# Issuing each group of row DMAs after the preceding group has landed

**Profiler page.** The page is one execution under the profiler, slowest core; times in us unless marked ns, Lnnn a source line. Parts: engine busy times, 40 slices in busy tenths (PEclk is TensorE's granted clock), DMA queues, the critical chain, the costliest instruction groups (busy, mean ns, idle before and its releaser), DMA issues. The chain is left out here.

```text
span 1606.9 us, 22839 instructions
## 1 busy us (share of the span) xinstructions
PE 1265.8 (79%) x6360; PEld 1029.7 (64%) x6360; DVE 1014.2 (63%) x5131; ACT 566.7 (35%) x1505; POOL 912.4 (57%) x876
## 2 busy tenths in 40 slices
PE   4486878788877888878877888886788888787878
PEld 3365667567656666766755766675666667576667
DVE  6566867656676575667756665776566488566433
ACT  1143445323333333333433332333532334253233
POOL 3664556456555555645645655555555565565563
PEclk8698999899988998989989998999889899899999
DMA  4322222123221122222111222211123222111221
GB/s 138 96 76 69 62 72 57 51 57 94 83 53 42 46 65 55 81 83 58 46 41 36 78 73 80 61 47 38 47 55 90 57 72 56 36 34 49 67 79 47
DMA packets 109727, 101.52 MB, mean 63 GB/s; under 512 B 47596, under 2 KB 84588, under 8 KB 109152
## 3 DMA queue, kind: packets, MB, share of 16 engines
q0 software_dynamic: 69120, 57.72, 14.1%
q1 hardware_dynamic: 40048, 42.21, 8.4%
q10 hardware_dynamic: 432, 0.14, 0.0%
HBM read 264.64 MB, written 4.19 MB: 167 GB/s over the span
## 5 line engine op out<-in xcount | busy, mean ns | idle before, releaser
L454 POOL DMA_INDIRECT rows<-in_table,idx x864 | 899.6, 1041 | 672.2 <-PE ps_g L1068 292.3
L1068 PE MATMUL ps_g<-rows,diag 128*128 128x256 f32 x1728 | 469.3, 412 | 114.2 <-ACT diag L885 63.9
L1068 PEld LDWEIGHTS ps_g<-rows,diag 128*128 128x128 f32 x1728 | 341.9, 205 | 212.5 <-issue 94.4
L885 ACT ACTIVATE diag<-consts_sb,w 128x128 f32<-128x128 f32 x864 | 275.2, 389 | 414.2 <-DVE w L712 268.0
L702 DVE CUSTOM_DVE_ANT_0 products<-h,rows 128x256 f32<-128x256 f32 x864 | 345.8, 415 | 35.9 <-remote 24.7
L1032 PE MATMUL ps_sim<-wk_sb,ht_g 128*128 128x512 f32 x216 | 134.9, 778 | 88.4 <-ACT scored L928 30.5
L1032 PEld LDWEIGHTS ps_sim<-wk_sb,ht_g 128*128 128x128 f32 x216 | 50.7, 249 | 152.0 <-issue 132.6
L1044 PE MATMUL ps_u<-ht_g,wu_sb 128*128 128x128 f32 x864 | 110.4, 279 | 20.6 <-issue 14.2
L1054 PE MATMUL ps_g<-wd_sb,mlp_m 128*128 128x256 f32 x432 | 113.0, 403 | 4.7 <-issue 4.4
L1044 PEld LDWEIGHTS ps_u<-ht_g,wu_sb 128*128 128x128 f32 x864 | 103.6, 195 | 20.2 <-issue 13.2
L1044 PE MATMUL ps_a<-ht_g,wg_sb 128*128 128x128 f32 x864 | 108.2, 279 | 0.0
(11 more groups left out here) (139 smaller groups left out, 1459.9 us busy)
## 6 DMA issues: line engine op xcount, KB each, us to landing
up_sb<-in_table SPq DMA_DIRECT2D x48, 512.0 KB
rows<-in_table,idx POOLq DMA_INDIRECT x864
x_sb<-in_x SPq DMA_DIRECT2D x32, 128.0 KB
ctx_sb<-in_ctx SPq DMA_DIRECT2D x32, 128.0 KB
out_y<-o_sb SPq DMA_DIRECT2D x32, 128.0 KB
wg_sb<-in_wg_t SPq DMA_DIRECT2D x1, 1024.0 KB, 8.4
wu_sb<-in_wu_t SPq DMA_DIRECT2D x1, 1024.0 KB, 10.3
wd_sb<-in_wd_t SPq DMA_DIRECT2D x1, 1024.0 KB, 12.3
```

The source lines that it names most:

```text
L454: pool.indirect_dma_start(rows[:, GS * (n % RING) + j, :], None, table, bass.IndirectOffsetOnAxis(ap=idx[:, c.i % 2, GS * g + j:GS * g + j ...
L885: made = act.activation(diag[:, n % DIAGS, j - 1, :] if j else diag_last[:, :], ident, ACT.Copy, scale=w[:, c.i % 2, GS * g + j:GS * g + j ...
L1068: made = pe.matmul(ps_g[:, 0:D], diag[:, n % DIAGS, j - 1, :] if j else diag_last[:, :], up, start=(s == 0), stop=(s == SLOTS))
```

**Old kernel.**

| what | value |
|---|---|
| time, median of 3 runs (lowest to highest) | 1325.01 us (1324.24 to 1325.26) |
| span of the profiled execution | 1606.9 us |
| TensorE matmul busy | 1265.8 us (79%) |
| VectorE busy | 1014.2 us (63%) |
| GpSimd busy | 912.4 us (57%) |
| ScalarE busy | 566.7 us (35%) |
| mean granted TensorE clock | 0.901 |
| software DMA queue (the gathered rows) | 57.72 MB, 69120 packets, 14.1% of 16 engines' span |
| hardware DMA queue (tiles, table, weights) | 42.21 MB, 8.4% |

**Reference program.**

```python
x = x + tanh(g_xattn) * xattn(layernorm(x), ctx, ctx)
hidden = layernorm(x)
# product keys: 8 best of 128 keys on each side, then 8 best of the 64 pairs, per head
all_indices = ix[..., :, None] * NUM_KEYS + iy[..., None, :]
indices = take_along_axis(all_indices, pk)        # [b, t, 4 heads, 8]
down = down_embed[indices]                        # 4096 x 256 table
up = up_embed[indices]
w = einsum('btd,bthkd->bthk', hidden, down)
w = silu(w) * softmax(scores)
experts_states = einsum('bthk,bthkd->btd', w, up)
mlp = silu(hidden @ Wg.T) * (hidden @ Wu.T) @ Wd.T
x = x + tanh(g_ffn) * (mlp + experts_states)
```

**Change tried.** Before it issues group `n`, GpSimd also waits until the four DMAs of group `n - 1` have all raised the semaphore of their place in the ring. It is the same semaphore value on which VectorE waits before the dot products of group `n - 1`. The wait for free rows, the ring of 6 groups and the DMAs are as they were.

```diff
                 for g in range(GROUPS):
                     n = GROUPS * c.i + g
                     need(pool, rows_used, n - RING + 1)
+                    if n > 0:
+                        pool.wait_ge(gathered[(n - 1) % RING], 16 * GS * ((n - 1) // RING + 1))
                     hold(pool, pool_held)
                     for j in range(GS):
                         pool.indirect_dma_start(
```

**Outcome.** The kernel now needs 31.6% more time.

| | kernel before | changed kernel |
|---|---|---|
| time, median of 4 runs (lowest to highest) | 1325.13 us (1324.24 to 1326.18) | 1744.05 us (1737.77 to 1749.39) |
| ratio of the times, 95% interval | | 1.3163 [1.3139, 1.3187] |
| profiled span | 1606.9 us, and 1323.4 us taken again | 1739.2 us |

The change costs 418.9 us. The first profile of the kernel before recorded an execution that was held up and took longer than the timed ones, as three of 13 later executions of that kernel did too (1429 to 1967 us); the unchanged kernel was therefore profiled once more (last experiment), and that profile, of 1323.4 us, is compared here.

A forecast was written before the change was run, and what follows sets the result against it. GpSimd's issuing plus each group's exposed landing was to bound the kernel: 216 groups with 58 us of start and tail give 1613 us at 7.2 us a group, 1419 at 6.3; about 6.8 was chosen, 1530 us, range 1390 to 1660.

The forecast's parts named there:

- the landing comes in series with the issuing: On GpSimd: each group's landing adds to its issuing, 7.2 or 6.3 us a group, making GpSimd the bound.
- the slack is too small to hold the landing: On GpSimd: at most 0.7 us a group of slack in the timed run, too little to hold the landing.
- part of the issuing in the profile was the profiler's: Between GpSimd's issues: the 0.3 us gap may be mostly the profiler's, giving 6.3 us a group and 1419 us.
- The landing behind a group's last issue: On GpSimd after each group's fourth issue: 2.3 us, from a plain 2 KB load, as no row gives it.
- The issuing, taken at its usual 1.00 us: On GpSimd: a group's issuing costs 3 x 1.30 + 1.00 us, before the landing.
- The way to no loss: On GpSimd: 5.5 us a group fit in the 5.87 us other engines need; near 1325 us, chance 0.07 within 0.2%.
- start and tail: Outside the 216 groups: 58 us, the same as in the kernel before, added to the groups' sum.

**Why the prediction had the direction right and the size wrong.**

The forecast was 1530 us, in a range of 1390 to 1660 us; the kernel took 1744.05 us. The main cause of the loss is that a group's landing, until then hidden under the issuing of later groups, became part of every group on GpSimd, which had little slack. GpSimd's gaps between groups grew from 172.0 to 587.3 us, by 415.4 us, and the kernel from 1325.13 to 1744.05 us, by 418.9 us. With the wait moved one group further back, so that a landing can lie under the next group's 5.2 us of issuing, the kernel took 1324.69 us. So a wait that is already met costs nothing; one that is not costs the rest of the landing, and the time from the landing to the next issue.

- **That the landing comes in series with the issuing, and GpSimd becomes the bound: right.** In the changed kernel GpSimd waited for free rows once, for 2.7 us, and no wait for indices is listed. With the wait at every second group only, the kernel took 1499.15 us: half the waits, 41% of the loss.
- **That the slack is too small to hold the landing: right.** The prediction put it at no more than 0.7 us a group. The undisturbed profile of the kernel before has gaps of 0.80 us on average between groups, of which 0.30 us is the gap between any two issues.
- **That part of the issuing in the profile was the profiler's: wrong, and the first of two steps that failed.** The prediction saw a profiled span of 1606.9 us beside a timed 1325.01 us, and allowed that the 0.3 us between two issues might be the profiler's. It therefore took 6.8 us a group instead of the 7.2 us that its rows gave, 1530 us instead of 1613 us. Every later profile lies within 0.4% of its timed median (1739.2 us beside 1744.05 us for the changed kernel), and wherever issues follow each other without a wait they are typically 1.30 us apart. With a wait after every single DMA the kernel took 3174.55 us, where about 4142 us would have followed if the 0.3 us had been the profiler's and the landing that much longer. The long span belonged to one held-up execution. Its issues were as in all later profiles, 1.00 us each and 0.30 us of gap; its waits were not (292.3 us for free rows, against 111.0 us in the second profile). This step was 83 us of the 214 us by which the forecast fell short.
- **The landing behind a group's last issue, taken as 2.3 us from a 2 KB load: too small, the second step that failed and the largest shortfall.** The gap behind a group was 2.73 us on average (median 2.59, largest 5.2). The gaps sum to 587 us, where 216 landings of 2.3 us make 497 us: 90 us too little. That the term came this near is luck. The 2.3 us ran from the start of the load's issue to its landing, but the prediction added them behind the full 1.00 us of the row DMA's issue, and it had no term for the time after the landing. In the changed kernel's trace, which records the landing for 180 of the 216 groups, the last DMA of a group landed on average 2.89 us after its issue began, which is 1.87 us after that instruction ended; the next issue began 0.86 us after the landing (0.85 to 0.97 us). VectorE, where it waited for the same landings, began 0.14 us after them. So 1.00 us counted twice stood in for 0.86 us left out. The choice of row was open as well: the DMA view of the kernel before has another 2 KB load at 3.4 us and a 128 KB load at 2.8 us, and a row DMA here moves 57.72 MB / 864 = 67 KB. The Trainium skill, in "DMA: Bandwidth & Descriptors" (Anatomy of one DMA), gives about 2.0 us plus the bytes over 436 GB/s for a DMA issued by GpSimd, so an estimate of 2.15 us by that page; the trace's median landing is 2.8 us from issue, and the measurement decides.
- **The issuing, taken at its usual 1.00 us: slightly too small.** The mean is 1.035 us, as some issues take up to 1.54 us, and the gaps inside a group average 0.32 us. A group's issuing is then 5.11 us instead of 4.90 us, worth 46 us.

- **The way to no loss, an issue of 1.0 us and a landing of 1.5 us, together 5.5 us a group: not borne out.** Issues that follow each other stood 1.30 us apart, and the shortest gap behind a group in the changed kernel's trace is 2.30 us.

With the measured means, 216 groups of 5.11 us of issuing, 215 gaps of 2.73 us and 48 us of start and tail make 1739 us, the profiled span. The form of the sum was right: its terms were short by 83, 90 and 46 us, and the start and tail were 10 us too long.

One more reading of the profile bears on this. An instruction of 1.00 us on GpSimd's row looks like the whole DMA, but the rows land 2.8 us after its start. The Trainium skill says so in "Perfetto Trace Analysis" (DMA Instruction — SWDGE (GPSIMD)): the profiler's end of such an instruction is the end of descriptor writing, not of the data's movement. The trace agrees that the movement goes on behind it: with a wait after every single DMA, the landing came 1.77 us on average after the end of the instruction, and a median idle time of 2.5 us followed each before the next could begin.

**What to carry to other kernels.**

A wait for a transfer's landing on the engine that issues the next transfer costs the rest of the landing and the way back to issuing each time it is not yet met (1.87 and 0.86 us here, in place of a plain gap of 0.30 us). One group more in flight, with 5.2 us of issuing between, made it free. Where a profiled span is far above the timed run, profile once more before any row is discounted: here the issues' durations and spacing were true, and the waits belonged to an odd execution. Price an exposed landing from the end of the issuing instruction and not from its start, and add the time from the landing to the next issue.

**What the hardware showed beside this.**

TensorE's mean granted clock, as a share of its upper level of 2.4 GHz, was lower where its busy share was lower: 0.97 at 87% (the kernel before, profiled again), 0.938 at 81% (wait at every second group), 0.901 at 74% (the changed kernel) and 0.726 at 50% (wait after every DMA). In the same order the weighted sums' matmuls took 389, 410, 446 and 587 ns on average. That did not set the time of the changed kernel, where VectorE ahead of them waited 605.8 us for rows; but the busy time of an engine that idles more is no measure of more work.
